# A graph block with attention-like scores: the next batch's first gather in two halves, one ahead of the scores, v behind y1

## The edit

In the loop over steps, the PE order changes from kT, v, S, y1, m1 half 0, m1 half 1 to kT, m1 half 0, S, y1, v, m1 half 1. v takes banks 6 and 7, which two of the four S blocks have just left, and waits for their scores; z of the next step waits for the copies of v. ScalarE widens H behind `g_high(i, 1)` and no longer behind the copies of v, and copies v between the two halves of the high part of m1. The first step before the loop and the last batch's stages behind it keep their order.

```diff
-        v_bank, S_bank, y1_bank, m1_bank = (4, 5), (6, 7, 0, 1), (2, 3), (4, 5)
+        v_bank, S_bank, y1_bank, m1_bank = (6, 7), (6, 7, 0, 1), (2, 3), (4, 5)
...
         def v_banks(b):
-            return (6, 7) if b == LAST - 1 else v_bank
+            return (4, 5) if b == LAST else v_bank
...
                 if b >= 2:
                     pe.wait_ge(scored, NB * (b - 1))
+                    pe.wait_ge(v_ready, 2 * (b - 1))
...
                 for c in range(NB):
+                    if c % 2 == 0 and b < LAST - 1:
+
+                        pe.wait_ge(scored, NB * b + c // 2 + 1)
...
-                    if b >= 2:
-                        pe.wait_ge(v_ready, 2 * b - 2)
                 gather_edges(b, x_hi, x_lo, m1_bank, m1_filled, (half,))
...
                 make_kT(i - 1)
+
+
+                make_m1(i + 1, 0)
+                make_S(i - 1, range(NB))
+                make_y1(i, 0)
+                make_y1(i, 1)
+                make_y1(i, 2)
+                make_y1(i, 3)
                 make_v(i - 1)
-                make_S(i - 1, range(NB))
-                if first:
-                    make_y1(i, 0)
-                    make_y1(i, 1)
-                    make_y1(i, 2)
-                    make_y1(i, 3)
-                if prepare:
-                    make_m1(i + 1, 0)
-                    make_m1(i + 1, 1)
+                make_m1(i + 1, 1)
...
                 act.wait_ge(filled, 2 * b + h + 1)
+                if filled is m1_filled and b >= 2 and h == 0:
+
+                    act.wait_ge(y1_filled, 2 * b)
...
                 if first:
                     g_high(i, 1)
+                copy_H(i + 1)
+                if first:
                     make_r(i, 0)
...
                 kT_high(i - 1, 1)
-                copy_v(i - 1, 0)
-                copy_v(i - 1, 1)
                 if prepare:
-                    copy_H(i + 1)
                     copy_HT(i + 1)
...
                     edges_hi(m1_hi, i + 1, m1_filled, m1_bank, m1_hi_ready, 0)
+                copy_v(i - 1, 0)
+                copy_v(i - 1, 1)
+                if prepare:
                     edges_hi(m1_hi, i + 1, m1_filled, m1_bank, m1_hi_ready, 1)
```

## What the kernel has to compute

```python
def hypergraph_conv(x, adj, W, b):
    H = (adj != 0).astype(x.dtype)
    w = adj.reshape(N, -1)[:, :C]                  # first row of adj
    xw = jnp.einsum('ncd,hd->nch', x, W)
    Dn = 1 / einsum('nce,ne->nc', H, w)            # 0 where the sum is not positive
    Be = 1 / H.sum(axis=1)
    m = Be[:, :, None] * jnp.einsum('nce,nch->neh', H, xw)
    return Dn[:, :, None] * jnp.einsum('nce,neh->nch', H, m) + b

# layer 0: 256 -> 512 -> 256 features, then a residual and a layer norm
h = layer_norm(relu(hypergraph_conv(x, adj, W1, b1)), gamma, beta)
x = _layernorm(x + hypergraph_conv(h, adj, W2, b2) + x)
# layer 1: a score for each node, a softmax over the nodes
q, k = jnp.split(x @ Wqk, 2, axis=-1);  v = x @ Wv
agg = jnp.einsum('bij,bjd->bid', adj, k * mask[:, :, None])
w = inv_scale * mask * jnp.einsum('bid,bid->bi', q, agg)
x = _layernorm(x + jax.nn.softmax(w, axis=1)[:, :, None] * v)
```

## Baseline

| | |
|---|---|
| median of 3 runs | 677.35 us (676.32 to 677.58) |
| the profiled execution | 675.92 us, its span 673.9 us |
| granted TensorE clock, mean | 0.993 of full speed |
| PE busy | 651.1 us (97% of the span) |
| PE weight loads | 596.3 us (88%) |
| VectorE busy | 580.9 us (86%) |
| ScalarE busy | 350.1 us (52%) |
| GpSimd busy | 206.8 us (31%) |
| the chain that ended last, by engine | PE 87%, DVE 3%, ACT 2%, POOL 1% |

### Its profile

How to read it: one execution, slowest core, us unless ns; L and a number is a source line. 1 busy time by engine, 2 the same in 40 slices (tenths; PEclk the granted TensorE clock), 3 DMA queues, 4 the chain that set the end, 5 groups by cost and what they waited for, 6 DMA issues and landing times.

```text
span 673.9 us, 11894 instructions
## 1 busy us (share of the span) xinstructions
PE 651.1 (97%) x4382; PEld 596.3 (88%) x4382; DVE 580.9 (86%) x1561; ACT 350.1 (52%) x683; POOL 206.8 (31%) x183
## 2 busy tenths in 40 slices
PE   8979999999999999999999999999999999999992
PEld 7778999989899899989989998998989899898871
DVE  5878899898898988889898888989888998988586
ACT  5554546555554755555474555647455465645321
POOL 0244233332513324251332424133242323323201
PEclk9999999999999999999999999999999999999997
DMA  8743331332333124233322423232143323100001
GB/s 298 135 125 53 105 79 48 94 95 64 79 111 79 48 74 113 66 79 106 68 62 63 114 75 79 83 91 63 64 107 82 78 61 98 32 1 33 1 1 62
DMA packets 75770, 53.43 MB, mean 79 GB/s; under 512 B 45248, under 2 KB 62528, under 8 KB 75712
## 3 DMA queue, kind: packets, MB, share of 16 engines
q1 hardware_dynamic: 75712, 52.66, 29.4%
HBM read 36.34 MB, written 8.39 MB: 66 GB/s over the span
## 4 chain that ended last, share of the span: by engine, by line
PE 87%; DVE 3%; ACT 2%; POOL 1%; issue 0%; POOLq 0%; ACTq 0%
PE bank L319 17%; PE bank L432 12%; PE bank L443 12%; PE bank L363 11%; PE bank L347 9%; PE bank L338 8%; PE bank L414 6%; PE bank L403 6%; PE bank L382 3%; PE bank L373 2%; PE bank L386 1%; POOL gy L1263 1%; DVE stats L854 1%; ACT HT L604 0%; DVE wide L903 0%
## 5 line engine op out<-in xcount | busy, mean ns | idle before, releaser
L443 PE MATMUL bank<-W2T_hi,wide 128*128 128x256 f32 x512 | 93.7, 281 | 0.0
L627 ACT ACTIVATE r<-z 128x512 f32<-128x512 f32 x64 | 40.3, 630 | 98.8 <-DVE z L850 98.4
L1244 POOL TENSOR_TENSOR varp<-moments,eps_col 128x4 f32<-128x4 f32 x48 | 10.0, 209 | 265.8 <-DVE moments L863 265.8
L363 PE MATMUL bank<-W1T_hi,gy 128*128 128x512 f32 x256 | 81.7, 390 | 1.5 <-ACT gy L637 1.5
L443 PEld LDWEIGHTS bank<-W2T_hi,wide 128*128 128x128 f32 x512 | 79.9, 190 | 1.1 <-issue 0.4
L619 ACT ACTIVATE wide<-bank,Be 128x256 fp32r<-128x256 f32 x128 | 53.7, 471 | 42.4 <-PE bank L319 40.5
L838 DVE SCALAR_TENSOR_TENSOR wide<-bank,Be,wide 128x256 fp32r<-128x256 f32 x128 | 54.0, 473 | 24.9 <-ACT wide L619 24.9
L1263 POOL TENSOR_TENSOR gy<-y,gy 128x512 fp32r<-128x512 f32 x32 | 42.4, 1327 | 99.3 <-ACT gy L663 99.3
L443 PE MATMUL bank<-W2T_lo,wide 128*128 128x256 f32 x256 | 71.9, 281 | 0.0
L319 PE MATMUL bank<-gy,H 128*128 128x256 f32 x512 | 62.9, 281 | 3.1 <-POOL gy L1263 3.1
L319 PEld LDWEIGHTS bank<-gy,H 128*128 128x128 f32 x512 | 61.3, 189 | 3.4 <-issue 3.4
(11 more groups left out here) (141 smaller groups left out, 1621.0 us busy)
## 6 DMA issues: line engine op xcount, KB each, us to landing
adj_raw<-in_adj_dram SPq DMA_DIRECT2D x15, 1024.0 KB, 5.6
x_raw<-in_x_dram SPq DMA_DIRECT2D x16, 512.0 KB, 3.9
out_dram<-result SPq DMA_DIRECT2D x15, 512.0 KB, 3.2
row<-in_adj_dram SPq DMA_DIRECT2D x16, 256.0 KB, 3.8
maskrow<-in_nodemask_dram SPq DMA_DIRECT2D x16, 256.0 KB, 3.3
adj_raw<-in_adj_dram SPq DMA_DIRECT2D x4, 256.0 KB, 4.7
y<-in_L_gnn_W_dram SPq DMA_DIRECT2D x1, 512.0 KB, 7.8
v<-in_L_gnn_W_dram SPq DMA_DIRECT2D x1, 512.0 KB, 11.0
```

Source lines behind the costliest of these rows:

```text
L363: last = pe.matmul(bank[z_bank[c]][:, :], g[:, d, cols(c)], w[:, d, :], start=(d == 0 and g is gy_hi and w is W1T_hi), stop=(d == DB - 1 a ...
L443: last = pe.matmul(bank[y1_banks(b)[c // 2]][:, cols(c % 2, D)], s[:, k, cols(c)], w[:, k, :], start=(k == 0 and s is rT_hi and w is W2T_h ...
L627: act.activation(r[:, c, :], z[:, c, :], ACT.Relu).then_inc(r_ready, 1)
```

## Measured

The kernel needs nearly the same time, 0.3% more.

The kernel got slower: 679.14 us (median of 11 runs, 677.85 to 680.41) where the kernel before, timed beside it, took 676.32 us (675.45 to 678.95). The ratio is 1.003, with a 95% interval of 1.0017 to 1.0043, that is 1.1 to 2.9 us of 676.3. This ratio and those of the experiments are the ones on record for all the runs together, not quotients of two medians: 679.14 / 676.32 alone would be 1.004. The profiled executions have spans of 676.0 us after and 673.9 us before.

A forecast was written before the change was run, and what follows sets the result against it. The prediction took TensorE to bound the kernel in the loop, with no matmul added or removed. To 677.35 us it added 14 steps x 0.1 us of stall, 1.4 us, giving 678.7 us, 8 times in 10 between 676.2 and 681.2.

The forecast's parts named there:

- TensorE bounds the loop: Loop: TensorE's stages follow with hardly a gap (v 2.83 us, S 5.44, gathers 7.54), so almost no idle time to win back.
- the slack in front of S: Before S: kT was ready early behind v; half of m1, 1.89 us, asks at 307.40, so 0.9 us of slack are spent.
- the stall: In front of S: TensorE stalls about 0.1 us a step from the wait and weight load, 14 x 0.1 = 1.4 us.
- widening H: On ScalarE: the widening falls into a gap of 5.86 us before r and costs nothing.
- the longer stretch between y1 and m2: TensorE has 4.7 us of work there instead of 3.8; GpSimd's 1.31 us split of y1 gets room, but was hardly waited for.
- The other side: Stage borders: gaps of 0.1 to 0.2 us a step close, giving 675.3 us; faster by over 0.2% had chance 0.14.

## Review

### Why the prediction was right

The prediction was 678.7 us, 1.4 us more than before, with 43% for slower and 43% for no difference; measured were 679.14 us and a ratio of 1.003 (1.0017 to 1.0043) to the kernel before, which took 676.32 us beside it.

The main cause of the loss is that TensorE comes to the score products S before their operand kT is ready. The new order fills the time behind the kT products with 1.89 us of gather where v filled 2.83 us. S grows from 5.44 to 5.62 us, a step of the loop from 39.70 to 39.83 us, and over 14 steps that is 1.8 us of the 2.1 us by which the spans differ. With kT made 0.2 us earlier, by moving one degree sum of 0.7 us on VectorE behind it, and everything else of the change left in place, the step was 39.71 us and the kernel took 676.62 us, 0.9994 of the kernel before (0.9984 to 1.0004); the same move in the kernel before gave 0.9999.

Point by point:

- That TensorE bounds the loop, with no idle time to win back: right. The profile has TensorE busy for 516.00 of the 516.00 us between 64 and 580 us in both kernels (the ends of matmuls are modelled, so a stall of 0.1 us does not show there), and with its loss removed the new order gives the old step to 0.01 us.
- That the slack in front of S would be spent: right, and to a tenth of a microsecond. The prediction had TensorE asking for kT at the moment the high part ends. In the trace of the changed kernel the weight load could have come at 308.01 us, the high part ended at 308.08 and the load started at 308.13. With kT delayed by another degree sum of about 0.6 us the changed kernel's step grew by 0.62 us, and the kernel took 687.3 us; the same delay left the kernel before at a ratio of 1.0002. That one had the slack, the changed one had none.
- That the stall would be about 0.1 us a step, from the wait and the weight load behind it: the mechanism was right, and the size came close, though the 0.1 us was not worked out and has some luck in it. The trace of the kernel before gives it: the high part of kT ended 0.07 us before the moment at which TensorE would ask for it (307.33 and 307.40), a load goes 0.12 us ahead of its matmul, and with the 0.05 us from the end of the high part to the load, which only the changed kernel showed, 0.12 + 0.05 - 0.07 = 0.10 us. The first pair of S's matmuls takes 0.57 us instead of 0.45, since its first weight load no longer runs under the matmul before it, and a second load waits for the last low part of kT, which costs its pair 0.03 us; with about 0.03 us in the pairs behind it S is 0.18 us longer. Against it g, the product H m1 behind the gathers, is 0.04 us shorter; it stays so when kT comes sooner, so that comes from the new order, but no run isolated the reason. The step is 0.13 us longer, and 0.13 for 0.1 makes 1.8 us for 1.4.
- That widening H would cost nothing: right. It takes 1.92 us in ScalarE's gap before r (the relu of z), which was 5.86 us, and 3.65 us of idle time are left between the two.
- That the longer stretch between y1 and m2 would give room to the split of y1 and win no time: right. The split ended 0.5 us ahead of m2 before and 1.4 us ahead after, and nothing had waited there.
- The other side, in which small gaps at the stage borders close and the kernel is faster: it did not come, for the profile shows no gaps on TensorE that could close. ScalarE's copies that count H do come sooner, at 307.98 us instead of 310.83. VectorE reaches y1 0.75 us sooner, counted from the start of the x1 transposes (316.89 - 301.01 = 15.88 us instead of 316.91 - 300.28 = 16.63), but only because TensorE makes y1 sooner: from y1's first matmul it is 3.14 us after (316.89 - 313.75) and 3.13 before (316.91 - 313.78), and before it had idled 0.52 us for those products. But for g's 0.04 us no stage of TensorE became shorter; y1 takes 5.65 us in either order and v 2.83.

The weight loads deserve a word. The Trainium skill, Perfetto Trace Analysis, section "Tensor Engine Instruction (MATMUL, LD_WEIGHTS)", says that weights can be loaded to a background buffer, and that this was not looked into thoroughly. This case's trace agrees that a load runs beside the matmul before it: it starts 0.12 us ahead of its own matmul in the kernel before. When the load came late and started together with its matmul, the pair took 0.12 us more; that price the page does not give.

The Trainium skill, TensorE: Matmul & The Clock Gate, section "The mechanism", says in its list "What overlaps and what doesn't" that a weight load overlaps a running matmul only if their row groups differ. The text ahead of that list names a second case, a load into the background buffer. Here every load fills all 128 rows, and the trace shows them overlapping: weight loads are busy for 88% of the span beside matmuls at 97%. So the line of the list, taken by itself, does not hold for these loads, and the measurement decides; whether they go into a background buffer no run here shows.

What stays open: the measured medians differ by 2.8 us, the spans by 2.1 us and the 14 steps by 1.8 us. The interval (1.1 to 2.9 us) holds all three. From the first kT product of the fourteenth step to that of the last batch it is 67.74 us in the kernel before and 68.12 in the one after, of which the fourteenth step explains 0.13. It is 67.9 in both kernels whose kT came sooner and in the kernel before with kT later, though all three have the old length of a step, so 0.1 to 0.2 us of the rest is rather the execution than the order. What makes up the rest between 2.1 us and the medians' 2.8 us no trace shows; how many executions of a set lose time at the start (told at the end) is a likely part.

### What to carry to other kernels

Where one engine has no idle time left, a new order of its stages has nothing to win back, but it can lose: here the best of the new order was 39.71 us a step against 39.70. Ask of each stage that is moved how long it covered the work of other engines, and whether the filler in its place is as long. Here v covered 2.83 us, of which kT needed 2.0 (1.82 us from the start of v at 305.51 to the end of the high part at 307.33, 0.05 until the load starts, 0.12 for the load ahead of its matmul), and half of m1 covers 1.89. If the filler is too short, shorten the chain that it covers before giving the order up: work of the same engine that nobody is waiting for, here one degree sum on VectorE, can go behind it. With that the changed kernel took 676.62 us, 0.9994 of the kernel before.

### What the runs showed of the hardware that was not expected

A weight load that comes 0.12 us late costs TensorE 0.12 us although no matmul is listed as waiting: in the list of waits of the changed kernel the matmuls of S do not appear, only its weight loads do, and the first pair of matmuls has become longer (0.73 us from the start of the first to the end of the second instead of 0.62). A stall of this size is to be looked for in the durations and in the weight loads, not in the matmuls' idle time; a longer one shows in both, 9.1 us for the loads and 6.3 us for the matmuls over 14 steps when kT was delayed by another 0.6 us in each.

Time moves between executions at the start as well, and the granted clock shows why. The first kT product of the loop began at 64.6 us in the changed kernel and at 66.6 us in the one whose degree sum was moved so that kT comes sooner; their code ahead of the loop is the same. In the latter the granted clock was 1.2 GHz, half of full speed, from about 46.7 to 50.1 us, and the first 32 matmuls of m2 took 5.52 us; in the changed kernel and in the kernel before it stayed at 2.4 GHz there, and they took 3.9 to 4.0 us. In each of these executions TensorE had idled 2.2 to 2.3 us just before, waiting for GpSimd's split of y1, so the same wait was followed by the lower clock in some executions and not in others; what decides it no run shows. The spans of the changed kernel and of the one with kT sooner are 676.0 and 676.1 us, and only the length of the steps tells them apart.
